# A four-layer graph network on one core: the sine table asked for first, the issue orders of the fill rewritten, more clock-keeping products

## The diff under test

It does four things. The first ACTIVATE, which touches one element, asks for Sin in place of Relu. A small product (`arel_slope`) is made in another DVE function. The call lists of all engines get another order, mostly over groups 0 to 7, and with smaller swaps, repeated for each group, behind them. The clock-keeping products of the fill go from 48 to 64 in more blocks, and those at the end from 21 to 26 in three blocks in place of two.

```diff
 # ACT
-            nc.scalar.activation(wait_rider[:, 1:2], minus_one[0:1, :], ACT.Relu)
+            nc.scalar.activation(wait_rider[:, 1:2], minus_one[0:1, :], ACT.Sin)
...
                 if g == 0:
-                    act.wait_ge(s_prep_dve, PREP_ANGLE)
+                    act.wait_ge(s_prep_dve, PREP_ANGLE + 1)
...
             exponentials("L0", 0)
             copy_values_0(1)
             encode_time()
-            sum_above_one(0)
             elu_negative(0)
             copy_pieces("L0", 1)
             elu_exp(0)
             relu_part("L0", 1)
+            sum_above_one(0)
+            relu_transposed("L0", 2)
             exponentials("L0", 1)
-            relu_transposed("L0", 2)
             copy_values_0(2)
             layer_1_input(0)
             relation_transposed(0)
             elu_negative(1)
+            elu_exp(1)
             copy_pieces("L0", 2)
-            elu_exp(1)
             relu_part("L1", 0)
             relu_part("L0", 2)
+            edges_in_place(0)
             exponentials("L1", 0)
...
             elu_exp(2)
+            sum_above_one(2)
             layer_1_input(1)
-            sum_above_one(2)
-            edges_in_place(0)
...
 # POOL
             score_pieces_0(0)
+            rsqrt("L0", 1)
+            residual_and_bias(0)
+            residual_and_bias(1)
             attention_mask("L0", 1)
-            residual_and_bias(0)
-            rsqrt("L0", 1)
             score_pieces_0(1)
...
 # DVE
             def bound_angles():
                 after_prep(nc.vector.tensor_scalar(angle[:, :], angle[:, :], math.pi / 2,
                                                    PI_BELOW, ALU.add, ALU.min))
+                after_prep(nc.vector.tensor_scalar_max(angle[:, :], angle[:, :], -PI_BELOW))
+                assert dve_steps[0] == PREP_ANGLE
+
+            def prepare_time_terms():
                 dve.wait_ge(s_w_l1, 16 * N_L1)
                 nc.vector.tensor_scalar(arel_slope[:, :], arel_cols[:, :], SLOPE, None, ALU.mult)
-                after_prep(nc.vector.tensor_scalar_max(angle[:, :], angle[:, :], -PI_BELOW))
-                assert dve_steps[0] == PREP_ANGLE
-
-            def prepare_time_terms():
                 dve.wait_ge(s_prep_act, 1)
...
             prepare_time_terms()
+            spread_pieces("L0", 1)
+            elu_join(0)
             centre(2)
-            elu_join(0)
-            spread_pieces("L0", 1)
-            leaky("L0", 1)
             add_layer_0(0)
             norm_stats("L1", 0)
+            leaky("L0", 1)
             read_flag(0)
+            normalise("L1", 0)
             inverse_sum("L0", 1)
-            normalise("L1", 0)
...
 # PE, the fill
             keep_clock_up(10, ps["L1"])
             open_layer("L0", 0)
+            keep_clock_up(2, ps["L1"])
             project("L0", 0, None)
-            keep_clock_up(6, ps["L1"])
+            keep_clock_up(8, ps["L1"])
             pieces_transposed("L0", 0)
+            keep_clock_up(2, ps["L1"])
             scores_0(0)
             open_layer("L0", 1)
+            keep_clock_up(2, ps["L1"])
             project("L0", 1, None)
-            keep_clock_up(6, ps["L1"])
+            keep_clock_up(8, ps["L1"])
             mix_0(0)
             pieces_transposed("L0", 1)
-            keep_clock_up(7, ps["L1"])
+            keep_clock_up(5, ps["L1"])
             scores_0(1)
             han_projection(0)
             transpose_weights()
             open_layer("L0", 2)
             count_above(*FLAG_SUMS[0])
+            project("L0", 2, (values_copied["L0"], 0))
+            keep_clock_up(1, ps["L1"])
+            read_flag(0)
             keep_clock_up(2, ps["L1"])
-            project("L0", 2, (values_copied["L0"], 0))
-            read_flag(0)
             open_layer("L1", 0)
...
             prob_transposed("L1", 0)
+            keep_clock_up(4, ps_mix, (layer_done["L0"], 1))
             mix("L1", 0, xn["L1"])
             mix_0(2)
             weight_products()
             han_projection(2)
-            keep_clock_up(2, ps_mix, (layer_done["L0"], 1))
+            keep_clock_up(2, ps_mix)
...
             mix("L1", 1, xn["L1"])
-            keep_clock_up(7, ps_mix)
+            keep_clock_up(10, ps_mix)
...
 # PE, the end
-            keep_clock_up(11, ps["L0"], (layer_done["L0"], 15))
+            keep_clock_up(12, ps["L0"], (layer_done["L0"], 15))
             new_state_transposed(2, 15, (ag_lo_done[2], 15))
+            keep_clock_up(2, ps["L0"])
             neighbour_sum(3, 15, (new_hN[2], 15))
             hidden_candidate(3, 15, (hidden_done[2], 15))
             hidden_reset(3, 15, (r_done[2], 15))
             reset_products(3, 15)
+            candidate_products(3, 15, (pre_n_done[2], 15))
             new_state_transposed(3, 14, (ag_lo_done[3], 15))
-            candidate_products(3, 15, (pre_n_done[2], 15))
             update_products(3, 15, (z_done[2], 15))
-            keep_clock_up(10, ps["L0"])
+            keep_clock_up(12, ps["L0"])
             new_state_transposed(3, 15, (y_done, 14))
```

More of the change, by code:

```diff
@@ L504, in _ @@
             attention_mask("L0", 2)
+            attention_mask("L1", 1)
             residual_and_bias(2)
-            attention_mask("L2", 0)
-            attention_mask("L1", 1)
+            rsqrt("L1", 1)
             attention_mask("L0", 3)
-            rsqrt("L1", 1)
+            rsqrt("L2", 0)
             rsqrt("L0", 3)
-            rsqrt("L2", 0)
             score_pieces_0(3)
             score_pieces_2(0)
+            residual_and_bias(3)
             rsqrt("L1", 2)
             attention_mask("L2", 1)
+            attention_mask("L1", 2)
             attention_mask("L0", 4)
-            attention_mask("L1", 2)
-            rsqrt("L0", 4)
-            residual_and_bias(3)
             rsqrt("L3", 0)
             rsqrt("L2", 1)
-            residual_and_bias(4)
-            rsqrt("L1", 3)
+            rsqrt("L0", 4)
+            attention_mask("L1", 3)
             open_lo(0)
             score_pieces_0(4)
+            rsqrt("L1", 3)
             score_pieces_2(1)
-            attention_mask("L1", 3)
+            attention_mask("L0", 5)
+            residual_and_bias(4)
             gru_diff(1, 0)
             rsqrt("L0", 5)
+            attention_mask("L2", 2)
+            new_lo(1, 0)
             rsqrt("L2", 2)
-            attention_mask("L0", 5)
-            new_lo(1, 0)
-            residual_and_bias(5)
             rsqrt("L3", 1)
@@ L536, in _ @@
             score_pieces_0(5)
-            attention_mask("L2", 2)
+            attention_mask("L1", 4)
             open_lo(1)
+            residual_and_bias(5)
             gru_diff(2, 0)
             score_pieces_2(2)
-            attention_mask("L1", 4)
-            rsqrt("L0", 6)
+            attention_mask("L0", 6)
             new_lo(2, 0)
@@ L556, in _ @@
             score_pieces_2(3)
+            attention_mask("L2", 3)
             new_lo(2, 1)
-            attention_mask("L2", 3)
+            attention_mask("L1", 5)
+            gru_diff(1, 2)
+            attention_mask("L0", 7)
+            rsqrt("L2", 4)
             rsqrt("L0", 7)
-            gru_diff(1, 2)
             attention_mask("L1", 6)
-            attention_mask("L0", 7)
             new_lo(1, 2)
-            rsqrt("L2", 4)
             rsqrt("L3", 3)
@@ L715, in _ @@
             gru_diff(1, 12)
+            new_lo(1, 12)
+            attention_mask("L2", 14)
+            rsqrt("L3", 13)
             rsqrt("L2", 14)
-            new_lo(1, 12)
-            rsqrt("L3", 13)
-            attention_mask("L2", 14)
             open_lo(13)
@@ L725, in _ @@
             gru_diff(1, 13)
+            attention_mask("L2", 15)
             new_lo(1, 13)
@@ L1014, in _ @@
             copy_values_0(5)
+            open_nodes(1)
             add_hidden_bias(2, 0)
-            open_nodes(1)
+            open_state(1)
             reset_gate(2, 0)
-            layer_1_input(4)
-            open_state(1)
             open_state_hi(1)
             copy_pieces("L0", 5)
+            layer_1_input(4)
             update_gate(2, 0)
             relu_transposed("L2", 2)
+            relu_part("L0", 5)
             candidate(2, 0)
-            relu_part("L0", 5)
             sum_hi(1, 1)
             copy_values(2)
+            exponentials("L0", 5)
             add_hidden_bias(1, 1)
-            exponentials("L0", 5)
             reset_gate(1, 1)
+            new_hi(2, 0)
             copy_pieces("L2", 2)
+            new_nodes(2, 0)
             relation_transposed(4)
+            candidate(1, 1)
             relu_part("L2", 2)
-            new_hi(2, 0)
-            new_nodes(2, 0)
+            elu_negative(5)
+            sum_hi(3, 0)
+            elu_exp(5)
             exponentials("L2", 2)
-            elu_negative(5)
-            candidate(1, 1)
-            elu_exp(5)
             update_gate(1, 1)
-            sum_hi(3, 0)
+            add_hidden_bias(3, 0)
             copy_prob("L2", 2)
-            add_hidden_bias(3, 0)
```

(135 more changed lines are left out.)

389 lines of the change are left out of this document (190 added, 199 removed).

## The computation

```python
h = relu(layernorm(x)); x = x + L0(h)   # attention, softmax over axis 1, ELU, projection
h = relu(layernorm(x)); x = x + L1(h)   # relation scores + cos(adj * time_w) @ t_rel, softmax
h = relu(layernorm(x)); x = x + L2(h)   # attention, softmax over axis 2
h = relu(layernorm(x)); x = x + L3(h)   # three GRU steps:
#   m = h @ weight[i]; aggr = A^T m; r, z = sigmoid(...); n = tanh(i_n + r * h_n); h = (1-z)*n + z*h
```

## Baseline

| what | value |
|---|---|
| time, median of 3 runs | 502.69 us (501.14 to 503.07) |
| the profiled execution's own time | 502.23 us |
| its span in the profile | 499.9 us |
| PE busy | 467.8 us (94%) |
| VectorE (DVE) busy | 431.5 us (86%) |
| ACT busy | 429.3 us (86%) |
| GpSimd (POOL) busy | 366.3 us (73%) |
| chain that ended last | PE 66%, DVE 12%, ACT 8%, POOL 6%, issue 6% |

### Profiler output for the unedited kernel

One profiled execution on the slowest core, in us unless ns is written; L12 is line 12 of the kernel. 1 busy time (PEld: TensorE's weight loads), 2 busy tenths in 40 slices (PEclk: granted clock), 3 DMA queues, 4 the chain that ended last, 5 costly groups with the idle time before them and its releaser, 6 DMA issues.

```text
span 499.9 us, 10094 instructions
## 1 busy us (share of the span) xinstructions
PE 467.8 (94%) x3044; PEld 402.6 (81%) x3044; DVE 431.5 (86%) x1335; ACT 429.3 (86%) x1022; POOL 366.3 (73%) x446
## 2 busy tenths in 40 slices
PE   6687778999999999999999999999999999999986
PEld 5575676878888888889898989898888888778765
DVE  7568789899899999999999999999989978887643
ACT  2848888899999999999999999999999889887652
POOL 6736575888978888889897989888884967474431
PEclk9878999999999999999999999999999999999999
DMA  7991000000000000000000000000000000000001
GB/s 185 252 291 33 2 0 2 2 2 1 0 24 2 23 2 22 1 3 22 1 23 2 22 1 24 1 23 1 22 2 24 2 22 1 24 0 22 8 14 42
DMA packets 20634, 14.35 MB, mean 29 GB/s; under 512 B 2656, under 2 KB 17760, under 8 KB 20576
## 3 DMA queue, kind: packets, MB, share of 16 engines
q1 hardware_dynamic: 19728, 13.41, 9.7%
q10 hardware_dynamic: 848, 0.23, 0.3%
HBM read 9.44 MB, written 4.19 MB: 27 GB/s over the span
## 4 chain that ended last, share of the span: by engine, by line
PE 66%; DVE 12%; ACT 8%; POOL 6%; issue 6%; DVEq 0%; POOLq 0%; ACTq 0%
PE ps_side L2672 6%; PE ps_row L2535 4%; PE ps_row L2561 4%; PE ps_side L2535 4%; PE ps_side L2678 3%; PE ps_z L2678 3%; PE ps_side L2680 3%; PE ps_side L2679 3%; PE ps_z L2680 3%; PE ps_z L2679 3%; PE ps_row L2647 3%; PE ps_row L2657 2%; DVE xn_L L1631 2%; PE ps_L L2640 2%; ACT prob_L L793 2%
## 5 line engine op out<-in xcount | busy, mean ns | idle before, releaser
L427 POOL TENSOR_TENSOR diff<-hTf,gate_r 128x512 f32<-128x512 f32 x48 | 62.7, 1315 | 27.4 <-ACT gate_r L894 27.3
L793 ACT ACTIVATE prob_L<-prob_L,negm_L 128x128 f32<-128x128 f32 x188 | 73.1, 401 | 2.0 <-DVE negm_L L1676 2.0
L411 POOL TENSOR_TENSOR rstd_L<-veps_L,minus_half 128x4 f32<-128x4 f32 x63 | 69.3, 1100 | 5.3
L432 POOL TENSOR_TENSOR hT_lo<-hTf,hT_hi 128x512 fp32r<-128x512 f32 x32 | 41.9, 1308 | 36.0 <-ACT hT_hi L900 35.9
L1631 DVE SCALAR_TENSOR_TENSOR xn_L<-x_sb,stats_L,rstd_L 128x128 f32<-128x128 f32 x192 | 59.4, 374 | 5.9 <-POOL rstd_L L411 3.3
L2672 PEld LDWEIGHTS ps_side<-adj_sb,hN 128*128 128x128 f32 x384 | 48.7, 192 | 4.9 <-ACT hN L906 2.0
L456 POOL TENSOR_SCALAR mask_L<-adj_sb 128x512 bf16<-128x512 int32 x31 | 51.7, 1668 | 0.8 <-issue 0.8
L2672 PE MATMUL ps_side<-adj_sb,hN 128*128 128x128 f32 x384 | 51.0, 276 | 0.8 <-ACT hN L906 0.8
L1619 DVE BATCH_NORM_STATS2 stats_L<-x_sb 128x6 f32<-128x256 f32 x126 | 47.1, 423 | 1.6 <-DVE many L1897 0.8
L1726 DVE TENSOR_TENSOR ag_lo<-ps_side,ag_hi 128x512 fp32r<-128x512 f32 x48 | 32.8, 684 | 9.3 <-ACT ag_hi L867 8.3
L1733 DVE SCALAR_TENSOR_TENSOR gate_r<-gate_r,hidden_n 128x512 f32<-128x512 f32 x48 | 32.8, 682 | 9.4 <-ACT gate_r L883 6.4
(11 more groups left out here) (241 smaller groups left out, 1541.8 us busy)
## 6 DMA issues: line engine op xcount, KB each, us to landing
out_dram<-x_sb SPq DMA_DIRECT2D x16, 256.0 KB, 2.3
x_sb<-in_x_dram SPq DMA_DIRECT2D x1, 768.0 KB, 7.0
adj_sb<-in_adj_dram SPq DMA_DIRECT2D x1, 768.0 KB, 7.0
x_sb<-in_x_dram SPq DMA_DIRECT2D x2, 256.0 KB, 3.8
adj_sb<-in_adj_dram SPq DMA_DIRECT2D x2, 256.0 KB, 4.2
w_ih_sb<-in_L_gnn_w_ih_dram SPq DMA_DIRECT2D x1, 192.0 KB, 4.6
w_hh_sb<-in_L_gnn_w_hh_dram SPq DMA_DIRECT2D x1, 192.0 KB, 4.8
w_l_sb<-in_L_gnn_weight_dram SPq DMA_DIRECT2D x1, 192.0 KB, 3.0
```

The costliest lines, as they stand in the source:

```text
L411: nc.gpsimd.tensor_tensor(rstd[u][:, :], veps[u][:, :], minus_half[:, :], ALU.pow).then_inc(rstd_done[s], 1)
L427: nc.gpsimd.tensor_tensor(diff[k][:, :], hTf[k][:, :], gate_r[k][:, :], ALU.subtract).then_inc(diff_done[k], 1)
L432: nc.gpsimd.tensor_tensor(hT_lo[k + 1][:, :], hTf[k + 1][:, :], hT_hi[k + 1][:, :].bitcast(F32), ALU.subtract).then_inc(new_hT_lo[k], 1)
L793: last = nc.scalar.activation(part(prob[u], b), part(prob[u], b), ACT.Exp, bias=negm[u][:, b:b + 1], scale=-1.0, accum_out=psum_row[u][:, ...
```

## Measured

New time over old: 0.9883, so faster.

The changed kernel takes 496.40 us (median of 4 runs, 496.37 to 496.87) against 502.65 us: 6.25 us less, a ratio of 0.9883 with a 95% interval of 0.9862 to 0.9904. The profiled runs took 496.87 and 502.23 us, with spans of 494.8 and 499.9 us, so the two traces have 5.1 us of the gain between them. PE's busy time rose from 467.8 to 471.4 us, with 21 clock products added.

What follows compares the result with a forecast made beforehand. PE, busy for 100.00 of 100 us in the middle, was taken as the bound, leaving the fill to gain: 3.4 - 1.2 + 1.2 + 0.3 = 3.7 us earlier, 499.0 us, 8 times in 10 between 495.5 and 502.8.

Steps and rivals of the forecast that it cites:

- The spread, and with it the scores: In the fill, DVE's spread of group 1's pieces starts at about 21.5 us instead of 24.95: 3.4 us earlier.
- The added table load: On ACT in the fill, group 0's exponentials need an added 1.28 us load; ACT reaches the sine about 0.9 us later.
- The count's price: On ACT in the fill, the 2.41 us count now stands ahead of group 1's exponentials and gives back 1.2 us.
- The clock, 1.2 us: Keeping PE's clock up shortens its 10.07 us between 25 and 37.5 us by up to a quarter; 1.2 us gained.
- The rest of the reordering and the end: The remaining reordered calls and the kernel's end together gain 0.3 us.
- The middle "can only keep that up": In the middle PE is busy 100.00 of 100 us; swaps behind group 7 gain nothing and only keep that up.

## Afterwards

### Why the prediction was right in its direction and too small in its gain

The prediction was 499.0 us, a gain of 3.7, with a range of 495.5 to 502.8; the time is 496.40, a gain of 6.25, within the range.

The main cause of the outcome is the one that it named. Before, DVE made group 1's score pieces behind a join that waited for ACT's ELU, and the ELU stood behind a count of 2.4 us that nobody needed yet; PE waited 4.86 us for it. With only these two calls moved in the old kernel, the time fell from 502.45 to 497.95 us (ratio 0.9923), and group 1's attention product came at 30.48 us where it had been at 35.52, as early as with the whole change (30.54); 0.56 us of these 5.04 stood before the two moves act. The other 1.55 us of time belong to the rest of the change; in the traces what is left of it is a shorter end.

- The spread, and with it the scores, 3.4 us earlier: right for the scores, 25.72 - 22.27 = 3.45 us, and in part by luck. Two terms behind it were off and cancelled: the spread ran 4.22 us earlier (20.73 against 24.95), but the block of clock products that stands ahead of the scores ran at half clock and held PE until 22.27.
- The added table load: right that asking for the sine first saves no load and adds one. The sine's load came 0.36 us later (17.56 against 17.20), not 0.9, since the work ahead of it ran 0.3 us earlier and ACT had waited 0.15 us for PE there before. With Relu asked for first in the changed kernel, the load was gone and the kernel took 495.21 us; at equal clocks, the way from group 0's scores to group 1's product is 0.92 us shorter. The Trainium skill, page "ScalarE: Activation LUTs", section "What ACT_TABLE_LOAD costs", gives 1283 ns for a load and some 1380 ns more to drain the engine. The trace agrees on the first (1.28 us) and shows nothing of the second: the load starts 0.02 us behind the ACTIVATE ahead of it (13.49 + 0.60, then 14.11), and the next one starts 0.02 us behind the load.
- The count's price of 1.2 us: this is the step that failed, by its size. The count moved into a gap of ACT. It ran from 23.86 to 26.28, while PE was still transposing weights and group 2's input, which ACT could take only after 26.1. ACT's exponentials of group 1 still started 1.58 us earlier (26.79 against 28.37), as soon as DVE had their maxima (26.68 + 0.08). The one wait for the count that PE shows is 0.32 us, ahead of the product that adds it up (26.42): so it cost at most that, in place of 1.2. A call of 2.4 us costs only what it overlaps of work that is ready.
- The clock, 1.2 us: the size was too small and the cause misplaced. From the start of ELU's projection to the product that adds up the count, PE needed 4.87 us before (26.53 to 31.40) and 3.30 after (23.12 to 26.42), the wait of 0.32 us included: the same products took 1.89 us less, at a granted clock of 0.50 from 25.4 to 30.5 us before and 1.00 from 24 to 30 us after. So the lead of 3.45 us at the scores had grown to 4.98 there and at group 1's product. Weight transposes that follow each other by 0.21 us before follow by 0.11 us after. But the two moves alone give the same 0.11 us: what brought the clock back there is that the wait was gone, not more clock products. In all eight traces it goes together: 0.21 us in the two with a wait of 4.9 to 5.1 us ahead of the scores, 0.11 us in the six with one of 1.32 us or less. With the new clock products alone in the old kernel, the wait stayed (about 5 us) and the time was 501.73 us (ratio 0.9988, interval 0.9969 to 1.0008). With the old clock products in the changed kernel it took 498.42 us (ratio 0.9898, interval 0.984 to 0.9955), but one of its runs, at a granted clock of 1.00, took 495.35 us, faster than any run of the change: a gain from the new ones is not shown.
- The rest of the reordering and the end, 0.3 us: about right in sum, and by luck. In the traces it is three terms that nearly cancel: 1.41 us gained between the products of groups 1 and 7, 2.14 us lost in the middle, 0.85 us gained at the end. The end is as short with the old clock products in the changed kernel, and as long as before with the new ones in the old kernel, so this gain is the orders'.
- The middle "can only keep that up": wrong by about 2 us. A group takes 27.08 us there, not 26.80, so the lead falls from 6.39 us at group 7 to 4.25 at group 15. PE is shown busy for 100.00 of 100 us in both; the loss shows only in its count of instructions, 662 against 670. With PE's old order put back in the middle it was still 27.00 us, so PE's order is the smaller part. Most of the loss shows at two places where PE now starts right behind another engine: at the product of L2's pieces, 0.09 to 0.15 us later in its rhythm than before, behind POOL, and at the second projection of the period, which takes 1.16 us in place of 1.06, behind ACT. Which swaps of these engines bring that about was not isolated.

### What to carry to other kernels

Look in the fill for the wait behind which the slow clock begins: here what removed the wait also brought the clock back behind it, and products that filled the wait did not shorten it. When engines run fixed lists, ask of each call ahead of a waiting one whether anyone needs it yet, and follow the chain over two engines, since moving the call on one of them may give only a part of the gain. An engine shown busy for all of a stretch can still lose time: compare its count of instructions, or the period from group to group.

### What the runs showed of the hardware

The granted clock of the same program is not the same in each run. Two kernels with the same fill had 0.86, 0.98 and 0.88 in one trace and 1.00 throughout in the other, from 12.5 to 50 us, and group 2's product moved by 1.62 us, 0.51 of it before 12.4 us. There the granted clock shows 1.00 in both, yet the first ten clock products, the same in both kernels, took 4.51 and 3.92 us (3.92 to 4.64 over all eight traces). The Trainium skill says, on the page "TensorE: Matmul & The Clock Gate", section "What's actually happening", that what the gate does at the start of a kernel varies from run to run with its phase. The traces agree that it varies; the phase cannot be seen in them.

In the trace of the change, the five clock products (ten passes) at 20.04 took 2.44 us at a granted clock of 0.51 (20.0 to 22.3 us), after PE had waited 0.50 us ahead of the product before them; in the other kernel with the same fill, at a granted clock of 1.00, they took 1.33 us after the same wait. So a block meant to keep the clock up can run at half clock itself, and here it then held up the scores that stood behind it: they started at 22.27, while their last input, ACT's copy of the transposed pieces, was there at 21.34 + 0.27 = 21.61.

In the middle, the first product of a run of 512-column products that follows one of 128 columns takes 0.47 to 0.48 us in the records where those behind it take 0.39 to 0.40, and the second starts 0.31 to 0.32 us after it instead of 0.23. An order that breaks a run in two pays about 0.08 us there:

```profile
227.54 0.48 PE L2678 MATMUL ps_side<-ag_hi,wih_lo 128*128 128x512 f32 x1
227.85 0.39 PE L2679 MATMUL ps_side<-ag_lo,wih_hi 128*128 128x512 f32 x1
228.09 0.39 PE L2680 MATMUL ps_side<-ag_hi,wih_hi 128*128 128x512 f32 x1
```

These are rows of the change. In the kernel before the same three stood behind three others of their kind (231.84 to 233.01), and all six started 0.23 to 0.24 us apart. The new order joins as many runs as it breaks: behind its swaps the two kernels are level again to 0.01 us in this period, so these 0.08 us are not where the middle loses.
